# Attention and a quantised linear layer on one core: sums inverted on 128 partitions and spread by transfers, the division on GpSimd, both ends rearranged

## The chip, the cores and the metric

One core of one Trainium2 chip runs the whole kernel. The metric is the device time of one execution in microseconds. The kernel before took 457.84 us, the median of three runs (457.63, 457.84 and 462.5).

## The reference

The input x has 32 batches of 256 positions and 128 features. It is normalised along the features (xn). Two results are computed from xn and added to x.

```python
xn = _layernorm(x, axis=-1)
q = _rope(xn @ Wq.T + bq); k = _rope(xn @ Wk.T + bk); v = xn @ Wv.T + bv      # 16 heads of 8
attn = softmax(einsum('bhqd,bhkd->bhqk', q, k) / sqrt(8), axis=-1)
a = einsum('bhqk,bhkd->bhqd', attn, v).transpose(0, 2, 1, 3).reshape(B, S, D) @ Wo.T + bo
f = bf16((fp8(xn * sx) @ fp8(Wf * sw).T) / (sx * sw) + bf)                    # one scale for all of xn
out = x + a + f
```

The scale sx comes from the largest absolute value of all of xn, so the quantised layer of the first batch can't finish before all of x has been normalised.

## The kernel before, in words

**Batches, pairs, steps.** The 32 batches are worked on one after the other, four to a round of the loop, and each in eight steps s = 0 to 7. Two batches (an even one and the next odd one) are a pair, and the projections q and k are made for a pair at once. The engines run their own programs and meet at semaphores only. Each program calls its per-batch function with rising batch numbers, some batches ahead or behind the one that TensorE scores: "batch n, step s" below is TensorE's.

**TensorE (PE), one step.** For two of the 16 heads it computes the scores of batch n with keys on the partitions (ps_cols, L1047) and, for batch n + 1 or n + 2, the scores with queries on the partitions (ps_rows, L1021). Then it sums the values of two steps before (ps_values, L1078), and then does one side job through the single buffer ps_side: q0, q1, k0, k1 (halves of the projections of a pair four batches ahead), v0, v1, turn_maxima, turn_values, turn_heads and out. Two tables, EVEN and ODD, say which side job stands at which step of an even or an odd batch; FIRST_JOBS and the other tables say the same for the start.

**VectorE (DVE)** takes the row maxima of ps_rows (L894, once a step, two buffers), and does the part of side jobs that needs it: for turn_values the reciprocal of the sums (L904) and the multiplication into heads (L910), for out the addition of biases (L929, L930). At step 5 it scales xn of the batch before for the quantised layer (scale_x8).

**ScalarE (ACT)** takes the exponentials (L658, two buffers of ps_cols), copies ps_values to valuesT (copy_values, L705), and empties the other side jobs from ps_side.

The maxima and the sums ride along as a ninth column: v_pad holds ones, so ps_values gets, for every head, eight rows of values and one row of sums, with the positions along the free axis. turn_values puts the positions on the partitions (four transposes), DVE inverts 32 sums per partition and multiplies, turn_heads turns the result back (two transposes), and ACT copies it to headsT, which out multiplies with woT.

**GpSimd (POOL)**, per batch k: cut(k % 2, ...) takes q or k of a pair, applies the rotation (L512, L515, L518) and splits the result into two float16 parts (L525, L527, the last one signals low_cut); finish(k - 2) adds the two results (L584); add_bias(k - 1) is L555; quantise(k - 1) is L565 to L576. cut(0, ...) is q and stands in even k, cut(1, ...) is k and stands in odd k.

**SP** only issues transfers, from one list in order; where an entry waits, all behind it wait. For even k: load_xc(k + 4), store_parts(1, k + 2), load_shift(k), store_result(k - 3), load_stacks(k + 2), load_stacks(k + 3), store_parts(0, k + 4), load_shift(k + 1), store_result(k - 2). store_parts(c, k) waits for the low_cut of that pair, load_shift(k) for the turned maxima of batch k (four transfers, L424), load_stacks(k) for both stores of the pair and for the last reader of the buffer. PE's first scores of batch k wait for the first of the four transfers of load_shift(k), and the row scores of batch k, which begin at step 3 of batch k - 2, for load_stacks(k).

```python
if s % 2 == 0 and j == 0:
    pe.wait_ge(shift_loaded[s // 2][k % 2], (it * 2 + k // 2 + 1) * 16)
...
sp.wait_ge(low_cut, pair * 2 + c + 1)
...
cut(k % 2, it, k + 4 - k % 2)
```

## Time and profile before

| what | before |
|---|---|
| median of the runs | 457.84 us |
| the profiled execution's own time | 456.95 us |
| its span | 455.2 us |
| mean granted clock of TensorE | 0.964 |
| PE busy | 414.9 us (91%) |
| DVE busy | 399.3 us (88%) |
| ACT busy | 377.9 us (83%) |
| POOL busy | 315.2 us (69%) |

The span runs from the first to the last instruction that the profile shows, and the execution's time has 1.75 us around it. Matmuls overlap one another, so a busy PE is not a PE at its peak. SP has no busy time of its own: its transfers and its waits are listed apart.

### The profile page before, as it was taken

How to read it: one execution, taken by the hardware profiler on the slowest of the kernel's cores; microseconds unless marked ns; L12 is line 12 of the kernel's file. 1: busy time of each engine (PE TensorE's matmuls, PEld its weight loads, DVE VectorE, ACT ScalarE, POOL GpSimd, SP SyncE). 2: the span in 40 equal slices, each digit the busy share in tenths (PEclk: the TensorE clock that was granted, in tenths of full speed). 3: DMA queues.
4: the chain of work that ended last, by engine and by line, in shares of the span. 5: the costliest groups of instructions: out<-in, count | busy, mean ns of one | idle time of the engine just before them, and what ended most of it. 6: DMA issues, size and time to landing. Idle time of an engine off the chain costs nothing.

```text
span 455.2 us, 15152 instructions
## 1 busy us (share of the span) xinstructions
PE 414.9 (91%) x5006; PEld 178.4 (39%) x5006; DVE 399.3 (88%) x651; ACT 377.9 (83%) x814; POOL 315.2 (69%) x404
## 2 busy tenths in 40 slices
PE   3578988999999999999999999999999999999992
PEld 1244433443434343434444343434343444343331
DVE  5998998999999999999999999999999999999322
ACT  3788586898888988888888898888889999888870
POOL 5799673787777777777777777877777777633333
PEclk9995698999999999999999999999999999999996
DMA  7960412324242423233241424142424232320000
GB/s 206 284 187 7 134 55 70 109 70 130 73 141 73 140 70 110 75 99 110 70 129 69 139 70 126 57 130 70 139 70 140 72 116 75 89 67 14 14 13 23
DMA packets 69177, 43.60 MB, mean 96 GB/s; under 512 B 3731, under 2 KB 65686, under 8 KB 69142
## 3 DMA queue, kind: packets, MB, share of 16 engines
q1 hardware_dynamic: 68614, 42.88, 30.8%
q8 instruction: 21, 0.34, 0.3%
q10 hardware_dynamic: 528, 0.26, 0.2%
q14 instruction: 14, 0.11, 0.1%
HBM read 21.89 MB, written 17.30 MB: 86 GB/s over the span
## 4 chain that ended last, share of the span: by engine, by line
PE 74%; ACT 7%; DVE 7%; issue 5%; POOL 4%; DMA 1%; ACTq 0%; POOLq 0%
PE ps_values L1078 26%; PE ps_cols L1047 21%; PE ps_side L1103 7%; ACT probs L658 6%; PE ps_side L1108 4%; PE ps_side L1120 4%; PE ps_side L1148 4%; DVE maxima L894 3%; PE ps_side L1142 3%; DVE largest L794 2%; PE ps_rows L1021 2%; POOL xn L495 1%; PE ps_cols L982 1%; DMA xg<-in_L_attn_x 1%; ACT valuesT L705 1%
## 5 line engine op out<-in xcount | busy, mean ns | idle before, releaser
L894 DVE TENSOR_REDUCE maxima<-ps_rows 128x4 f16<-128x1024 f32 x256 | 305.2, 1225 | 18.0 <-PE ps_rows L1021 18.0
L658 ACT ACTIVATE probs<-ps_cols 128x512 f32<-128x512 f32 x512 | 278.0, 597 | 28.2 <-PE ps_cols L1047 24.9
L1078 PE MATMUL ps_values<-probs,v_pad 128*32 128x256 f32 x2048 | 163.8, 392 | 2.3 <-ACT valuesT L705 1.2
L1047 PE MATMUL ps_cols<-q_stack,k_stack 32*128 32x256 f16 x1024 | 131.7, 274 | 9.4 <-DVE maxima L894 2.0
L1021 PE MATMUL ps_rows<-k_stack,q_stack 32*128 32x256 f16 x1024 | 131.5, 280 | 1.7 <-DVE maxima L894 1.7
L1047 PEld LDWEIGHTS ps_cols<-q_stack,k_stack 32*128 32x128 f16 x1024 | 44.1, 92 | 89.2 <-ACT probs L658 43.8
L565 POOL TENSOR_SCALAR x_magic<-x_magic 128x256 f32<-128x256 f32 x32 | 13.0, 407 | 79.3 <-DVE x_magic L943 43.1
L1078 PEld LDWEIGHTS ps_values<-probs,v_pad 128*32 128x32 f32 x2048 | 41.1, 108 | 58.0 <-issue 57.2
L1021 PEld LDWEIGHTS ps_rows<-k_stack,q_stack 32*128 32x128 f16 x1024 | 43.1, 93 | 5.7 <-issue 3.3
L512 POOL TENSOR_TENSOR turned<-turned,table 128x512 f32<-128x512 f32 x32 | 40.7, 1273 | 6.2 <-ACT turned L676 5.8
L676 ACT ACTIVATE turned<-ps_side,bias_cols 128x256 f32<-128x256 f32 x64 | 30.3, 473 | 15.2 <-PE ps_side L1103 14.1
L518 POOL TENSOR_TENSOR rotated<-turned 128x512 f32<-128x512 f32 x32 | 40.8, 1276 | 2.5
L515 POOL TENSOR_TENSOR turned<-turned,table 128x512 f32<-128x512 f32 x32 | 40.9, 1279 | 0.0
L527 POOL TENSOR_TENSOR parts<-rotated,parts 128x512 f16<-128x512 f32 x32 | 37.0, 1157 | 2.7
L929 DVE SCALAR_TENSOR_TENSOR ffn<-ps_side,small,bf_rows 128x256 bf16<-128x256 f32 x32 | 15.5, 484 | 21.4 <-PE ps_side L1151 20.7
L584 POOL TENSOR_TENSOR result<-attn,ffn 128x256 f32<-128x256 f32 x32 | 21.6, 675 | 16.7 <-DVE attn L930 16.7
L555 POOL TENSOR_TENSOR x_bias<-xg,bo_rows 128x256 f32<-128x256 f32 x32 | 23.3, 727 | 5.3 <-DVE bo_rows L919 5.3
L571 POOL TENSOR_TENSOR x_sum<-x_clipped,x_magic 128x256 f32<-128x256 f32 x32 | 23.3, 728 | 4.8 <-POOL x_clipped L567 2.0
L1148 PE MATMUL ps_side<-woT,headsT 128*128 128x128 f32 x128 | 23.3, 305 | 2.9 <-POOL x L576 2.9
L576 POOL TENSOR_TENSOR x<-x_sum,x_magic 128x256 bf16<-128x256 f32 x32 | 23.4, 730 | 2.9 <-PE ps_side L1108 0.8
L525 POOL TENSOR_SCALAR parts<-rotated 128x512 f16<-128x512 f32 x32 | 19.8, 620 | 7.6 <-POOL rotated L518 7.6
L1148 PEld LDWEIGHTS ps_side<-woT,headsT 128*128 128x128 f32 x128 | 17.1, 194 | 15.9 <-ACT v_pad L696 5.8
(104 smaller groups left out, 444.0 us busy)
## 6 DMA issues: line engine op xcount, KB each, us to landing
q_stack<-scratch_q SPq DMA_DIRECT2D x32, 256.0 KB, 3.3
k_stack<-scratch_k SPq DMA_DIRECT2D x32, 256.0 KB, 3.7
scratch_q<-parts SPq DMA_DIRECT2D x16, 256.0 KB, 2.5
scratch_k<-parts SPq DMA_DIRECT2D x16, 256.0 KB, 2.5
out<-result SPq DMA_DIRECT2D x32, 128.0 KB, 1.8
xc<-xnT SPq DMA_DIRECT2D x14, 256.0 KB, 2.4
scratch_q<-parts SPq DMA_DIRECT2D x16, 128.0 KB, 2.2
scratch_k<-parts SPq DMA_DIRECT2D x16, 128.0 KB, 2.2
```

The costliest lines, as they stand in the source:

```text
L512: g.tensor_tensor(turned[:, c, 1, :].rearrange("p (two w) -> p two w", two=2), q[:, ::-1], table[:, T_SIN:T_SIN + 2 * SEQ].rearrange("p (t ...
L515: g.tensor_tensor(turned[:, c, 2, :].rearrange("p (two w) -> p two w", two=2), q, cos, ALU.mult)\
L518: g.tensor_tensor(rotated[:], turned[:, c, 1, :], turned[:, c, 2, :], ALU.add).then_inc(pool_rotated, 1)
L527: g.tensor_tensor(parts[:, c, :, 1], whole, parts[:, c, :, 0], ALU.subtract).then_inc(low_cut, 1)
L658: nc.scalar.activation(probs[:, h % 8, :], ps_cols[:, h % 2, :], ACT.Exp, scale=SCALE)\
L676: ins = nc.scalar.activation(turned[:, c, 0, two * SEQ:(two + 1) * SEQ], ps_side[:, 0:SEQ], ACT.Identity, bias=bias_cols[:, two, c:c + 1])
L894: v.tensor_reduce(to, ps_rows[u % 2][:], AX.X, ALU.max, negate=True).then_inc(rows_reduced, 1)
L1021: ins = mm(ps_rows[u % 2][:, j, half, :], q_stack[rows, buf, t, half * P:(half + 1) * P], k_stack[rows, buf, t, :], start=True, stop=True)
L1047: ins = mm(ps_cols[:, j, kt * SEQ:(kt + 1) * SEQ], k_stack[rows, buf, t, kt * P:(kt + 1) * P], q_stack[rows, buf, t, :], start=True, stop= ...
L1078: ins = mm(ps_values[32 * j:32 * j + 32, g * SEQ:(g + 1) * SEQ], v_pad[:, buf, kt, h, :], probs[:, h % 8, kt * SEQ:(kt + 1) * SEQ], start= ...
L1103: ins = mm(ps_side[b * P // 2:(b + 1) * P // 2, 0:SEQ], w[:, two * P // 2:(two + 1) * P // 2], columns[:, b * SEQ:(b + 1) * SEQ], start=Tr ...
L1148: mm(ps_side[:, half * P:(half + 1) * P], headsT[:, half * P:(half + 1) * P], woT[:], start=True, stop=True)
```

## The change

- **Values are never turned.** turn_values and turn_heads go. valuesT gets two buffers. SP gathers the 16 rows of sums of a batch out of valuesT onto 128 partitions of 32 (gather_sums), DVE inverts them (invert_sums, at step 4), SP stores the inverses to memory outside the chip's buffers (store_inverse) and loads them back spread over the rows of each head (load_factor, 8 rows of 512 to 128 partitions). GpSimd multiplies valuesT by them (scale_heads), in even k ahead of cut, in odd k behind it. The order of rows that results is matched by a woT in two halves, padded with zeros, so that out has four float32 matmuls where it had two.
- **out runs three batches behind** (it ran two behind), the program has one more batch at its end, and x_bias has two buffers. The side jobs have other steps; turn_maxima goes ahead of the values of its step.
- **SP's list** has the three new transfers of each batch and another order, shown below.
- **The start**: the statistics of x are taken in four groups (there were five), two more of the eight maxima of xn stand ahead of the first row maxima or among them, v0 and v1 of the first pair go earlier.
- **The end**: the last batch's x is scaled and its bias added earlier, and DVE makes the last result.

The core of the diff:

```diff
-STATS_OF = [slice(0, 4), slice(4, 16), slice(16, 32), slice(32, 48), slice(48, 64)]
+LOADS_OF = [slice(0, 4), slice(4, 16), slice(16, 32), slice(32, 48), slice(48, 64)]
+STATS_OF = [slice(0, 4), slice(4, 16), slice(16, 40), slice(40, 64)]
...
-EVEN = {0: ("k0", 4), 1: ("out", -2), 2: ("turn_values", -1), 4: ("turn_maxima", 1), 5: ("turn_heads", -1),
-        6: ("k1", 4), 7: ("v0", 2)}
-ODD = {0: ("v1", 1), 1: ("out", -2), 2: ("turn_values", -1), 4: ("turn_maxima", 1), 5: ("turn_heads", -1),
-       6: ("q0", 5), 7: ("q1", 5)}
+EVEN = {0: ("q1", 4), 1: ("out", -3), 4: ("turn_maxima", 1), 5: ("k0", 4), 6: ("k1", 4), 7: ("v0", 2)}
+ODD = {0: ("v1", 1), 1: ("out", -3), 4: ("turn_maxima", 1), 7: ("q0", 5)}
...
-LARGEST_OF = {(0, 0): 1, (0, 1): 2, (0, 3): 3, (0, 4): 4, (0, 5): 5, (0, 6): 6, (1, 0): 7}
+LARGEST_OF = {(-2, 4): 2, (-2, 7): 3, (0, 1): 4, (0, 3): 5, (0, 5): 6, (1, 0): 7}
...
+        scratch_inverse = nc.dram_tensor("scratch_inverse", [8, 2 * SEQ], F32, kind="Internal").ap()
...
+            def gather_sums(it, k):
+                if exists(it, k):
+                    sp.wait_ge(values_copied, batch(it, k) + 1)
+                    pass_wait(sp, sp_passed)
+                    if due(count := batch(it, k)):
+                        sp.wait_ge(sums_inverted, count)
+                        pass_wait(sp, sp_passed)
+                    sp.dma_start(sums[:], valuesT[HEAD:P:16, k % 2].rearrange("r (c w) -> r c w", w=32))\
+                      .then_inc(sums_gathered, 16)
+
+            def store_inverse(it, k):
+                if exists(it, k):
+                    sp.wait_ge(sums_inverted, batch(it, k) + 1)
...
+                    sp.dma_start(scratch_inverse.rearrange("r (c w) -> (r c) w", w=32), inverse[:])\
+                      .then_inc(inverse_stored, 16)
+
+            def load_factor(it, k):
+                if exists(it, k):
+                    sp.wait_ge(inverse_stored, (batch(it, k) + 1) * 16)
+                    pass_wait(sp, sp_passed)
+                    if due(count := batch(it, k)):
+                        sp.wait_ge(heads_ready, count)
+                        pass_wait(sp, sp_passed)
+                    src = scratch_inverse.rearrange("r (one w) -> r one w", one=1).to_broadcast([8, 16, 2 * SEQ])
+                    sp.dma_start(factor[:], src).then_inc(factor_loaded, 16)
...
                 for k in range(0, UNROLL, 2):
-                    if not (isinstance(it, int) and batch(it, k) == 0):
+                    begin = isinstance(it, int) and batch(it, k) == 0
+                    gather_sums(it, k - 2)
+                    if not begin:
                         load_xc(it, k + 4)
+                    store_inverse(it, k - 2)
                     store_parts(1, it, k + 2)
-                    if not (isinstance(it, int) and batch(it, k) == 0):
+                    if not begin:
                         load_shift(it, k)
+                    load_stacks(it, k + 2)
+                    store_result(it, k - 4)
+                    load_factor(it, k - 2)
+                    load_stacks(it, k + 3)
+                    gather_sums(it, k - 1)
+                    store_inverse(it, k - 1)
+                    load_shift(it, k + 1)
+                    store_parts(0, it, k + 4)
                     store_result(it, k - 3)
-                    load_stacks(it, k + 2)
-                    load_stacks(it, k + 3)
...
-                    store_result(it, k - 2)
+                    load_factor(it, k - 1)
...
+            def scale_heads(it, k):
+                if exists(it, k):
+                    pool.wait_ge(factor_loaded, (batch(it, k) + 1) * 16)
+                    pool.wait_ge(values_copied, batch(it, k) + 1)
+
+                    if due(count := side("out", it, k - 1)):
+                        pool.wait_ge(side_written, count)
+                    g.tensor_tensor(headsT[:], valuesT[:, k % 2], factor[:], ALU.mult).then_inc(heads_ready, 1)
...
             def body(it):
                 for k in range(UNROLL):
+                    if k % 2 == 0:
+                        scale_heads(it, k - 2)
                     cut(k % 2, it, k + 4 - k % 2)
...
-                    finish(it, k - 2)
+                    if k % 2:
+                        scale_heads(it, k - 2)
+                    finish(it, k - 3)
+                    quantise(it, k - 1)
                     add_bias(it, k - 1)
-                    quantise(it, k - 1)
...
-                    if due(count := side("turn_values", it, k - 1)):
-                        act.wait_ge(side_written, count)
-                    nc.scalar.copy(valuesT[:], ps_values[:]).then_inc(values_copied, 1)
+                    if due(count := batch(it, k) - 1):
+                        act.wait_ge(heads_ready, count)
+                    nc.scalar.copy(valuesT[:, k % 2], ps_values[:]).then_inc(values_copied, 1)
...
+            def invert_sums(it, k):
+                if exists(it, k):
+                    dve.wait_ge(sums_gathered, (batch(it, k) + 1) * 16)
+                    if due(count := batch(it, k) * 16):
+                        dve.wait_ge(inverse_stored, count)
+                    v.reciprocal(inverse[:], sums[:]).then_inc(sums_inverted, 1)
...
-                    pe.wait_ge(side_read, side("turn_heads", it, j))
+                    pe.wait_ge(heads_ready, batch(it, j) + 1)
                     pe.wait_ge(x8_ready, batch(it, j) + 1)
                     for half in range(2):
-                        mm(ps_side[:, half * P:(half + 1) * P], headsT[:, half * P:(half + 1) * P], woT[:],
-                           start=True, stop=True)
+                        for g in range(2):
+                            mm(ps_side[:, half * P:(half + 1) * P],
+                               headsT[:, g * SEQ + half * P:g * SEQ + (half + 1) * P], woT[:, g, :], start=g == 0,
+                               stop=g == 1)
```

## Rows read from the trace of the kernel before

**Rows 1.** The page's head: span, then each engine's busy us, share, instructions.

```profile
span 455.2 us, 15152 instructions
...
PE 414.9 (91%) x5006; PEld 178.4 (39%) x5006; DVE 399.3 (88%) x651; ACT 377.9 (83%) x814; POOL 315.2 (69%) x404
```

**Rows 2.** Busy us by stretch: length, PE, PEld, DVE, ACT, POOL, clock, DMA share, GB/s.

```profile
250.00:274.10 24.10, 23.41 (x308) 9.88 (x300) 22.43 (x29) 21.48 (x47) 18.02 (x22) 1.00 0.32 99
```

**Rows 3.** Timeline of PE (start, us, line): first scores of batches 2 and 28.

```profile
81.90 0.28 PE L1047 MATMUL ps_cols<-q_stack,k_stack 32*128 32x256 f16 x1
...
395.30 0.28 PE L1047 MATMUL ps_cols<-q_stack,k_stack 32*128 32x256 f16 x1
```

**Rows 4.** Timeline of GpSimd, one batch: cut to the next cut; idle before in brackets.

```profile
264.19 1.28 POOL L512 TENSOR_TENSOR turned<-turned,table 128x512 f32<-128x512 f32 x1
...
266.78 1.28 POOL L518 TENSOR_TENSOR rotated<-turned 128x512 f32<-128x512 f32 x1
...
270.10 0.68 POOL L584 TENSOR_TENSOR result<-attn,ffn 128x256 f32<-128x256 f32 x1
270.73 0.73 POOL L555 TENSOR_TENSOR x_bias<-xg,bo_rows 128x256 f32<-128x256 f32 x1
273.62 0.41 POOL L565 TENSOR_SCALAR x_magic<-x_magic 128x256 f32<-128x256 f32 x1 [2.17 <-DVE x_magic L943]
...
276.15 1.26 POOL L512 TENSOR_TENSOR turned<-turned,table 128x512 f32<-128x512 f32 x1
```

**Rows 5.** Waits of the SP queue: for whom, us in total, times, longest.

```profile
SPq L128 <- POOL parts L527: 131.0, 29, 7.6
```

**Rows 6.** Groups of instructions: busy us, mean ns, idle before and its releasers.

```profile
L1120 PE MATMUL ps_side<-table,valuesT 128*128 128x128 f32 x128 | 21.4, 291 | 0.9 <-DVE attn L930 0.9
...
L910 DVE TENSOR_TENSOR heads<-ps_side,inverse 128x256 f32<-128x256 f32 x32 | 13.6, 425 | 2.9
...
L686 ACT COPY headsT<-ps_side 128x256 f32<-128x256 f32 x32 | 11.9, 372 | 4.5 <-PE ps_side L1142 3.3
...
L904 DVE RECIPROCAL inverse<-ps_side 128x32 f32<-128x32 f32 x32 | 11.2, 349 | 2.3 <-PE ps_side L1120 2.3
...
L794 DVE TENSOR_REDUCE largest<-xnT 128x1 f32<-128x1024 f32 x8 | 9.7, 1208 | 0.0
```

**Rows 7.** Timeline of PE: the two kinds of matmul of one out.

```profile
277.86 0.71 PE L1148 MATMUL ps_side<-woT,headsT 128*128 128x128 f32 x4
278.41 0.28 PE L1151 MATMUL ps_side<-w8T,x 128*128 128x128 bf16 x2
```

**Rows 8.** Timeline of SP, behind the cut that ends at 270.1: issues and their us.

```profile
270.24 0.57 SPq L394 DMA_DIRECT2D scratch_k<-parts  x1
...
271.65 2.27 SPq L424 DMA_DIRECT2D q_stack<-max_rows  x4
...
274.98 0.37 SPq L409 DMA_DIRECT2D q_stack<-scratch_q  x1
275.46 0.44 SPq L413 DMA_DIRECT2D k_stack<-scratch_k  x1
```

**Rows 9.** Transfers: count, KB each, median us from issue to landing.

```profile
k_stack<-scratch_k SPq DMA_DIRECT2D x32, 256.0 KB, 3.7
...
out<-result SPq DMA_DIRECT2D x32, 128.0 KB, 1.8
xc<-xnT SPq DMA_DIRECT2D x14, 256.0 KB, 2.4
...
raw<-in_L_attn_Wv SPq DMA_DIRECT2D x1, 64.0 KB, 2.2
...
bf_rows<-in_L_ffn_bias SPq DMA_DIRECT2D x1, 64.0 KB, 4.2
```

**Rows 10.** Timeline of PE at the end: last values, and the last out.

```profile
440.90 1.83 PE L1078 MATMUL ps_values<-probs,v_pad 128*32 128x256 f32 x24
...
449.39 1.19 PE L1148 MATMUL ps_side<-woT,headsT 128*128 128x128 f32 x4 [2.93 <-POOL x L576]
```

More of the change, by code:

```diff
@@ L72, in plan_side_jobs @@
     at = {}
-    for n in range(-4, BATCH + 2):
+    for n in range(-4, BATCH + 3):
         for s in range(8):
@@ L465, in _ @@
             rounds(sp, body)
+            gather_sums(ROUNDS, -2)
+            store_inverse(ROUNDS, -2)
+            store_result(ROUNDS, -4)
+            load_factor(ROUNDS, -2)
+            gather_sums(ROUNDS, -1)
+            store_inverse(ROUNDS, -1)
+            load_factor(ROUNDS, -1)
             for k in (-3, -2, -1):
@@ L681, in side_job @@
                     ins = nc.scalar.copy(max_rows[:, j % 2, :], ps_side16[0:HEADS, 0:SEQ])
-                elif name == "turn_heads":
-                    if due(count := side("out", it, j - 1)):
-                        act.wait_ge(side_written, count)
-                    ins = nc.scalar.copy(headsT[:], ps_side[:, 0:SEQ])
                 else:
@@ L736, in _ @@
             rounds(act, body)
-            act_batch(ROUNDS, 0)
-            act_batch(ROUNDS, 1)
+            for k in range(3):
+                act_batch(ROUNDS, k)
         @block.vector
@@ L755, in begin, with take_stats @@
                 ins.then_inc(dve_step, 1)
-            def take_stats(group):
-                dve.wait_ge(rows_loaded[group], 16)
-                for i in range(STATS_OF[group].start, STATS_OF[group].stop):
+            def take_stats(first, last):
+                for i in range(first, last):
+                    for load, tiles in enumerate(LOADS_OF):
+                        if i == tiles.start:
+                            dve.wait_ge(rows_loaded[load], 16)
                     v.bn_stats(stats[:, i, :], xg[:, i, :]).then_inc(stats_ready, 1)
@@ L778, in take_rstd @@
                 n = tiles.stop - tiles.start
-                first, square, part, factor = (ps_values[:, 16 * i:16 * i + n] for i in range(4))
+                first, square, part, factor = (ps_values[:, 32 * i:32 * i + n] for i in range(4))
                 dve.wait_ge(root_ready, group + 1)
@@ L946, in dve_batch @@
             def dve_batch(it, k):
+                last = isinstance(it, int) and it == ROUNDS
+                if last and k == 0:
+                    scale_x8(it, k - 1)
                 for s in range(8):
@@ L949, in dve_batch @@
                     side_job(it, k, s)
-                    if s == 5:
+                    if s == 4:
+                        invert_sums(it, k - 1)
+                    if s == 5 and not last:
                         scale_x8(it, k - 1)
@@ L965, in _ @@
             rounds(dve, body)
-            dve_batch(ROUNDS, 0)
-            dve_batch(ROUNDS, 1)
+            for k in range(3):
+                dve_batch(ROUNDS, k)
         @block.tensor
```

142 lines of the change are left out of this document (70 added, 72 removed).

## The prediction, made before the changed kernel ran

> **What bounds the kernel now.** The busy shares of the page come first [rows 1]: three engines lie between 83% and 91%, so no total says which one sets the pace, and a microsecond taken off any of them need not show. One pair of batches in mid-run takes 24.1 us; in it the tensor engine is busy 23.41, the vector engine 22.43, the scalar engine 21.48, GpSimd 18.02 [rows 2]. The same pace holds everywhere: from batch 2 at 81.90 to batch 28 at 395.30 are 13 pairs, 24.1 each; before lie 82 us, behind 60 [rows 3]. PE, DVE and ACT hand each other two-deep buffers and advance step by step (24.1/16 = 1.5 us a step). GpSimd has some 6 us a pair to spare: in the timeline it idles 2.17 before x_magic [rows 4]. The SP queue's waits look harmless too: 131 us, nearly all for GpSimd's last cut instruction [rows 5]. That row is the one to keep: SP is one list in order, and whatever stands behind a store of parts waits for GpSimd's cut, whether it needs it or not.
>
> **The change, part by part.** *Removed per batch*: on DVE the reciprocal 0.35 and the multiplication 0.43; on ACT the copy 0.37; on PE four and two transposes, 21.4/32 = 0.67 for the four and half for the two [rows 6]. *Added*: four more matmul records in "out", 0.55 to 0.71 (those there now are 0.71 at 277.86, the bf16 ones starting 0.55 on) [rows 7], and a reciprocal on DVE, at most 0.35. DVE would need 22.43 - 2 x 0.78 + 2 x 0.35 = 21.6 a pair, PE about 0.8 less than now. So these engines alone would allow 23 us or slightly less, some 1 us a pair.
>
> *GpSimd* gets scale_heads, one 128x512 addition's worth: 1.28 [rows 4]. A VectorE multiplication of half the size takes 0.43 [rows 6], so GpSimd is 1.5 times slower. The Trainium skill (GPSIMD Engine Reference, Engine selection) puts GpSimd at about 2 times VectorE for operations with two inputs and says to use VectorE. By that the multiplication would be 1.70 and the loop below 26.4 instead of 26.0; the row of GpSimd itself is nearer and decides.
>
> *The order of waits* decides. For even k:
> - GpSimd, iteration k, begins with scale_heads(k-2), which waits for factor(k-2). Behind it stand cut(0,k+4), finish, quantise, add_bias, and in iteration k+1 cut(1,k+4).
> - SP, iteration k, issues load_factor(k-2) behind store_parts(1,k+2), which waits for cut(1,k+2), and behind load_shift(k), load_stacks(k+2) and store_result(k-4). The sums were inverted and stored long before; only the place in the list makes the factor late.
>
> That closes a loop of one turn per pair. GpSimd's half [rows 4]: scale_heads 1.28, cut 264.19 to 270.10 = 5.91, finish 0.63, quantise 273.62 to 276.15 = 2.53, add_bias 0.73, second cut 5.91: 17.0 us. SP's half [rows 8]: the cut ends at 270.10, stores of parts and four shifts are issued until 271.65 + 2.27 = 273.92, that is 3.8; two stack loads at 0.48 and a store of the result at about the same 0.5, with the gaps between them 0.3: the factor is issued 5.6 after the cut. Its landing is not in the trace. Lower end 2.4, the 256 KB xc load that stands alone; upper ends 3.7, the k_stack load issued right behind another of 256 KB, and 4.2, bf_rows, a load spread from one row [rows 9]. The factor follows 512 KB of stacks and 128 KB of result, so I take 3.3, near k_stack. The loop is 17.0 + 5.6 + 3.3 + 0.1 to wake GpSimd = 26.0 us; ends 24.7 (2.4, no gaps) and 26.9. What GpSimd still does between cut(1) and the next scale_heads (scale_heads of the odd batch, finish, quantise, bias: 5.2) lies inside SP's 8.9, so it hides nothing and then idles about 3.7 a pair. PE is held through the same list: batch k's first columns need load_shift(k), issued behind the same cut. The gain on PE, DVE and ACT thus goes into waiting. Price: 26.0 - 24.1 = 1.9 a pair.
>
> How often: the cuts go to pair 30, so batch 4 to batch 28 are 12 turns: +22.8 us (bounds +7 and +34).
>
> *SP's issues*: three more per batch, about 0.5 each, 1.5 x 32; those outside the loop (gather, store_inverse, the odd batch's load_factor) stand in SP's waiting time [rows 5] and cost nothing; without that cover they would add up to 3 us a pair.
>
> *Front.* Three of eight 1.21 us maxima of largest [rows 6] leave the stretch in which DVE alternates them with row maxima; the turned values of the first batch fall away with 0.67 + 0.35 + 0.43 = 1.4. At most -3.6 - 1.4 = -5, at least 0 (the stacks of batch 2 may land no earlier). I take -3. The memsets and the two extra tiny transposes lie in time in which DVE waits for the first rows.
>
> *End.* Behind batch 28 no cut runs and the loop opens; four batches without turning save about 0.8 each, -3. Then the last values: now from 440.90 + 1.83 = 442.73 to 449.39, 6.7 us, until "out" [rows 10]. New: copy 0.6, gather, reciprocal 0.35, store, load, scale_heads 1.28. For the transfers the rows give 1.8 (out) to 2.4 (xc) [rows 9]: 2 + 2 + 2.4 with 0.4 of wake-ups, 9.0; the longer "out" adds 0.6, a total of +3. The order that lets quantise and bias go first removes GpSimd's wait of 2.93 there, which is already in the 6.7. Sum of the end: 0 (bounds -3 and +4).
>
> **Sum**: -3 + 22.8 + 0 = +20. The profiled execution took 456.95 for its span of 455.2; the median shown is 457.84, 0.9 more. Against the median that is 478.
>
> **Rivals.**
> 1. *The factor comes in time* (the other side). If load and list together took under 5.2 us behind the cut, GpSimd would never wait, and the next loop is the one through load_shift: 17.0, to the first shift's issue 1.55 (270.10 to 271.65), landing between 0.6 (its issue) and 1.8 (out), say 1.2, then two PE steps, 3.0, and the longer out 0.6, until "out" frees headsT for scale_heads: 23.3 a pair. -3 - 9.6 + 0 gives 445 (442 to 452). For it: three full engines are relieved. Against: the issues alone take 5.3. It decides from a loop under 24.1, 1.9 below my sum. Chance 0.12.
> 2. *No change*: loop 24.1 to 24.7, the landing at or below its lower end; 455 to 462. Chance 0.08.
> 3. *The factor load runs on half the DMA engines*, its source being 8 rows. 128 KB land in 1.8, 256 KB in 2.4, so 256 KB stream in some 1.2; doubled, +1.2 a turn, +14: 492. For it: bf_rows, spread from one row, took 4.2 for 64 KB where raw from Wv took 2.2. Against: bf_rows was issued behind the large x loads. The Trainium skill (DMA: Bandwidth & Descriptors, Why a DMA increments its semaphore by 16 and not by 1) says that a transfer goes to the largest number of engines up to 16 that divides the slowest dimension of both sides, here 8. No row here shows it apart from the queue. Chance 0.08.
>
> **Numbers.** The forecast keeps 0.72: the order of both lists is plain, what can fail is the size. Slower by over 1% (about what a measurement of this kernel can tell from no change): 0.72 + 0.08 = 0.80; within 1%: 0.08; faster: 0.12. Loop bounds alone give 462 to 489; with rival 3 and half of rival 2 the range is 459 to 492, which leaves out rival 1 and the tails.
>
> **What would show it.** Right: GpSimd's scale_heads waits 3 to 4 us for DMA factor in every second batch and not in the other; starts of that group 26 apart; PE idles about 2 us once a pair, ahead of ps_cols, for the shift; DVE and ACT shares fall below 85%; from batch 28 on batches take about 11. Wrong in size: the factor lands outside 2.4 to 4.2 behind its issue. Wrong in mechanism: scale_heads waits for PE's out or not at all, and the pair is 23 to 24.

## The result, and the profile after

The changed kernel takes 511.9 us against 459.8 of the kernel before in the same comparison, 1.110 times as long (95% interval 1.098 to 1.123). The forecast was 478, the range 459 to 492: the side was right, the time lies above the range, and the loss is two and a half times the one forecast. The profiled execution has a span of 506.3 us, 51.1 more than before. One execution in four of the changed kernel, of sixteen rows and of small factor, and two of shift first, ran in a slower state, which the ratios leave out and the medians keep.

The page's head, and the first line of the chain that ended last (shares of the span by engine), of the changed kernel, then that line of the kernel before:

```profile
span 506.3 us, 15195 instructions
...
PE 426.9 (84%) x4946; PEld 176.8 (35%) x4946; DVE 416.5 (82%) x612; ACT 364.7 (72%) x781; POOL 356.4 (70%) x437
...
POOL 29%; PE 19%; issue 14%; DMA 12%; SPq 12%; DVE 10%; ACT 3%; POOLq 1%; DVEq 0%; ACTq 0%
```

```profile
PE 74%; ACT 7%; DVE 7%; issue 5%; POOL 4%; DMA 1%; ACTq 0%; POOLq 0%
```

Against [rows 1] no engine but GpSimd (70% for 69%) is fuller in share, and the chain, which was TensorE's for 74%, now runs over GpSimd, transfers and SP's issues: a program that waits. Where it waits, by GpSimd's own waits (us in total, times, longest):

```profile
POOL headsT L637 <- DMA factor<-scratch_inverse: 82.1, 17, 6.7
```

The clearest ruler for the stages is ACT's copy of a batch's values, once a batch. Its timeline for batches 4 and 28, in the changed kernel and in the one before:

```profile
125.36 0.61 ACT L767 COPY valuesT<-ps_values 128x512 f32<-128x512 f32 x1
...
458.22 0.61 ACT L767 COPY valuesT<-ps_values 128x512 f32<-128x512 f32 x1
```

```profile
121.18 0.61 ACT L705 COPY valuesT<-ps_values 128x512 f32<-128x512 f32 x1
...
410.27 0.61 ACT L705 COPY valuesT<-ps_values 128x512 f32<-128x512 f32 x1
```

So the 51.1 us are: up to batch 4, +4.2; twelve pairs at 27.74 instead of 24.09, +43.8; behind batch 28, 48.1 instead of 44.9, +3.1. One pair in the loop, first GpSimd (start, us; idle before it in brackets), then SP:

```profile
270.64 1.16 POOL L578 TENSOR_TENSOR parts<-rotated,parts 128x512 f16<-128x512 f32 x1
271.76 1.32 POOL L637 TENSOR_TENSOR headsT<-valuesT,factor 128x512 f32<-128x512 f32 x1
...
276.37 0.73 POOL L606 TENSOR_TENSOR x_bias<-xg,bo_rows 128x256 f32<-128x256 f32 x1
282.47 1.27 POOL L637 TENSOR_TENSOR headsT<-valuesT,factor 128x512 f32<-128x512 f32 x1 [5.37 <-DMA factor<-scratch_inverse]
...
299.57 1.31 POOL L637 TENSOR_TENSOR headsT<-valuesT,factor 128x512 f32<-128x512 f32 x1
```

```profile
271.90 0.57 SPq L399 DMA_DIRECT2D scratch_k<-parts  x1
272.52 0.60 SPq L400 DMA_DIRECT2D scratch_k<-parts  x1
273.31 2.29 SPq L429 DMA_DIRECT2D q_stack<-max_rows  x4
275.99 0.38 SPq L414 DMA_DIRECT2D q_stack<-scratch_q  x1
276.49 0.43 SPq L418 DMA_DIRECT2D k_stack<-scratch_k  x1
277.27 0.39 SPq L471 DMA_DIRECT2D out<-result  x1
277.86 0.65 SPq L464 DMA_DIRECT2D factor<-scratch_inverse  x1
```

The loop reads straight off these two: from the even multiplication to the end of the cut of k 17.1 us (282.47 to 299.57, where the odd multiplication starts without waiting), from the cut's end to the factor's issue 6.1 (271.76 to 277.86), from the issue to the next even multiplication 4.6 (277.86 to 282.47). Together 27.8. Over the 13 turns between 100 and 455 us the last part has a median of 4.6 (4.2 to 5.2). The multiplication of the odd batch waits for nothing.

TensorE is held by the same list. Its first columns of a batch wait for the shift, and behind that stall the granted clock is at the lower of its two levels, 1.2 instead of 2.4 GHz, for about 3.4 us in this pair (granted 0.50 from 276.5 to 278.0 us; an f16 score matmul takes 0.39 instead of 0.27). TensorE's timeline, then the pair's busy time by engine (length, PE, PEld, DVE, ACT, POOL, granted clock, DMA share, GB/s):

```profile
275.24 0.39 PE L1121 MATMUL ps_cols<-q_stack,k_stack 32*128 32x256 f16 x1 [2.21 <-DMA q_stack<-max_rows]
```

```profile
264.28:291.92 27.64, 24.98 (x307) 9.81 (x306) 24.50 (x27) 20.87 (x46) 20.66 (x25) 0.94 0.36 106
```

Against [rows 2], DVE is busier, 24.50 against 22.43, although it lost two operations and got one. That is a second finding, taken up with the last experiment.

### The profile page after: what moved, and what is told of

It is laid out like the page before. It is cut to its first block, busy times and chain, and to the rows that moved or that the text cites. A ratio compares the mean times of both kernels' runs of the same rounds, so it can differ in the third digit from the quotient of the medians.

```text
span 506.3 us, 15195 instructions
## 1 busy us (share of the span) xinstructions
PE 426.9 (84%) x4946; PEld 176.8 (35%) x4946; DVE 416.5 (82%) x612; ACT 364.7 (72%) x781; POOL 356.4 (70%) x437
## 4 chain that ended last, share of the span: by engine, by line
POOL 29%; PE 19%; issue 14%; DMA 12%; SPq 12%; DVE 10%; ACT 3%; POOLq 1%; DVEq 0%; ACTq 0%
DVE maxima L959 6%; DMA factor<-scratch_inverse 6%; PE ps_values L1152 6%; PE ps_cols L1121 6%; POOL rotated L569 5%; POOL turned L563 5%; POOL turned L566 5%; SPq L429 3%; POOL parts L578 3%; PE ps_side L1212 3%; POOL parts L576 2%; ACT probs L725 2%; DMA sums<-valuesT 2%; PE ps_side L1177 2%; POOL x_sum L622 2%
## 5 line engine op out<-in xcount | busy, mean ns | idle before, releaser
L959 DVE TENSOR_REDUCE maxima<-ps_rows 128x4 f16<-128x1024 f32 x256 | 303.2, 1218 | 26.4 <-PE ps_rows L1095 25.4
L1121 PE MATMUL ps_cols<-q_stack,k_stack 32*128 32x256 f16 x1024 | 150.8, 281 | 46.1 <-DMA q_stack<-max_rows 19.1
L1152 PE MATMUL ps_values<-probs,v_pad 128*32 128x256 f32 x2048 | 172.4, 406 | 0.2
L1095 PE MATMUL ps_rows<-k_stack,q_stack 32*128 32x256 f16 x1024 | 148.2, 284 | 3.7 <-DVE maxima L959 3.6
L1121 PEld LDWEIGHTS ps_cols<-q_stack,k_stack 32*128 32x128 f16 x1024 | 47.1, 93 | 167.4 <-ACT probs L725 78.6
L637 POOL TENSOR_TENSOR headsT<-valuesT,factor 128x512 f32<-128x512 f32 x32 | 41.2, 1287 | 91.0 <-DMA factor<-scratch_inverse 82.1
L1212 PE MATMUL ps_side<-woT,headsT 128*128 128x128 f32 x256 | 42.1, 314 | 7.5 <-POOL headsT L637 6.0
L1095 PEld LDWEIGHTS ps_rows<-k_stack,q_stack 32*128 32x128 f16 x1024 | 45.4, 93 | 8.1 <-DVE maxima L959 5.7
L1212 PEld LDWEIGHTS ps_side<-woT,headsT 128*128 128x128 f32 x256 | 35.8, 217 | 23.3 <-issue 15.1
L578 POOL TENSOR_TENSOR parts<-rotated,parts 128x512 f16<-128x512 f32 x32 | 37.3, 1167 | 2.7
L1012 DVE TENSOR_SCALAR x_magic<-x_scaled 128x256 int32<-128x256 int32 x32 | 28.9, 903 | 1.1
L1009 DVE TENSOR_SCALAR x_scaled<-xnT,small 128x256 f32 (+1 forms) x32 | 24.3, 759 | 2.0 <-POOL x_sum L622 2.0
```

What stands on the lines that cost most here:

```text
L578: g.tensor_tensor(parts[:, c, :, 1], whole, parts[:, c, :, 0], ALU.subtract).then_inc(low_cut, 1)
L637: g.tensor_tensor(headsT[:], valuesT[:, k % 2], factor[:], ALU.mult).then_inc(heads_ready, 1)
L959: v.tensor_reduce(to, ps_rows[u % 2][:], AX.X, ALU.max, negate=True).then_inc(rows_reduced, 1)
L1095: ins = mm(ps_rows[u % 2][:, j, half, :], q_stack[rows, buf, t, half * P:(half + 1) * P], k_stack[rows, buf, t, :], start=True, stop=True)
L1121: ins = mm(ps_cols[:, j, kt * SEQ:(kt + 1) * SEQ], k_stack[rows, buf, t, kt * P:(kt + 1) * P], q_stack[rows, buf, t, :], start=True, stop= ...
L1152: ins = mm(ps_values[32 * j:32 * j + 32, g * SEQ:(g + 1) * SEQ], v_pad[:, buf, kt, h, :], probs[:, h % 8, kt * SEQ:(kt + 1) * SEQ], start= ...
```

## The experiments

All twelve in one table; the edits below it are shortened. "Batch 4" is the start of that batch's copy of values, "pair" a twelfth of the time from there to batch 28's, "end" what remains of the span; ratios with their 95% intervals. Each ratio is to the kernel before in the same comparison, so it compares kernels better than the median does.

| kernel | us | ratio to before | batch 4 | pair | end |
|---|---|---|---|---|---|
| before (medians of all comparisons) | 456 to 460 | 1 | 121.2 | 24.09 | 44.9 |
| changed | 511.9 | 1.110 [1.098, 1.123] | 125.4 | 27.74 | 48.1 |
| factor first | 536.1 | 1.172 [1.166, 1.178] | 128.8 | 29.47 | 54.1 |
| two factors | 544.5 | 1.193 [1.188, 1.198] | 129.3 | 30.01 | 53.5 |
| sixteen rows | 508.3 | 1.118 [1.112, 1.123] | 125.3 | 27.34 | 49.1 |
| start alone | 455.5 | 0.9979 [0.9960, 0.9999] | 119.7 | 24.12 | 44.9 |
| shift first | 510.8 | 1.109 [1.104, 1.115] | 126.7 | 28.17 | 48.2 |
| shift and factor first | 506.6 | 1.111 [1.106, 1.117] | 128.8 | 27.22 | 48.4 |
| two buffers | 509.2 | 1.119 [1.112, 1.126] | 127.5 | 27.41 | 48.6 |
| no transfers | 458.4 | 1.005 [1.001, 1.008] | 119.0 | 24.18 | 46.5 |
| small factor | 482.7 | 1.054 [1.050, 1.058] | 124.0 | 25.90 | 46.3 |
| scale behind cut | 477.1 | 1.045 [1.039, 1.052] | 123.8 | 25.13 | 48.3 |
| readiness | 467.8 | 1.022 [1.017, 1.028] | 121.1 | 24.63 | 50.3 |
| scale_x8 early (on the kernel before) | 495.9 | 1.086 [1.080, 1.092] | 125.4 | 27.11 | 43.9 |

**Factor first, two factors.** If only the factor's place in the list counted, issuing it earlier should give the loss back.

```
 store_parts(1, it, k + 2)
+load_factor(it, k - 2)
 if not begin:
     load_shift(it, k)
 load_stacks(it, k + 2)
 store_result(it, k - 4)
-load_factor(it, k - 2)
```

> One line moved in SP's list: load_factor(k-2) stands directly behind store_parts(1,k+2), ahead of the four shifts, the two stack loads and the result's store. Theory 'list' (the pair's length is the loop cut, SP's entries up to the factor, landing, scale_heads): the factor is issued 1.5 us behind the cut instead of 6.1, lands inside the 5.2 us that GpSimd still works, the wait of 5 us per pair for it goes, and the next loop is the one through the shift (17.1 + 1.5 + 0.7 + about 1.2 + 3.6 = 24.1); 12 turns at 27.7 - 24.1 less: about 468 us. Rival 'GpSimd' (the pair is long because GpSimd has 2.6 us more work and slows VectorE's scaling of x from 0.6 to 1.7 us): pair stays near 27, 505 us or more.

In the second, `factor` has two halves and `load_factor(k-2)` stands between `store_inverse(k-2)` and `store_parts(1, k+2)`.

> Two buffers for factor, and load_factor(k-2) right behind store_inverse(k-2), ahead of store_parts(1,k+2), so that it waits for no cut at all. Theory 'list': no wait for the factor in either batch; the shift is issued 1.5 us behind the cut, the pair 23.4 to 24, about 462 us. If it stays above 24.1 although no wait for the factor is left, the loop through the shift and out's single headsT, or VectorE's slower scaling, sets the pace. Rival 'GpSimd': 505 or more.

Both became slower still: a miss. GpSimd's waits, of the first and of the second kernel:

```profile
POOL headsT L637 <- PE ps_side L1216: 106.7, 17, 8.0
```

```profile
POOL headsT L637 <- PE ps_side L1216: 114.5, 17, 8.8
```

The factor is no longer what the even multiplication waits for; it is out, which must have read headsT. Out is late because TensorE is. In the first kernel's list, TensorE's timeline and GpSimd's:

```profile
283.91 0.60 SPq L400 DMA_DIRECT2D scratch_k<-parts  x1
284.76 0.62 SPq L464 DMA_DIRECT2D factor<-scratch_inverse  x1
285.58 2.28 SPq L429 DMA_DIRECT2D q_stack<-max_rows  x4
```

```profile
288.73 0.39 PE L1121 MATMUL ps_cols<-q_stack,k_stack 32*128 32x256 f16 x1 [3.08 <-DMA q_stack<-max_rows]
```

```profile
294.97 1.27 POOL L637 TENSOR_TENSOR headsT<-valuesT,factor 128x512 f32<-128x512 f32 x1 [6.99 <-PE ps_side L1216]
```

What stands ahead of the shift now makes the shift late: the factor's issue and, in the second kernel, its wait for the inverse to land in front of the parts. TensorE's stall grew from 2.2 to 3.1 us and its mean clock fell to 0.90 and 0.89. One late transfer was exchanged for another in the same list. The loop that rules now adds up too, and it is the one that the prediction's rival 1 put at 23.3: in the first kernel, on average, 17.2 from the even multiplication to the end of the second cut, 6.4 from there to TensorE's first columns, and 5.9 until out is done and GpSimd goes on, 29.5 a pair (in the second 17.2, 6.8 and 5.9).

**Sixteen rows** tests the forecast's third rival, that a source of 8 rows halves the DMA engines.

```
-scratch_inverse [8, 2 * SEQ]; one store of the inverse
+scratch_inverse [16, 2 * SEQ]; the inverse stored twice
-.to_broadcast([8, 16, 2 * SEQ])
+.to_broadcast([16, 8, 2 * SEQ])
```

> The order of the changed kernel, but the inverses are stored twice, in 16 rows, and the factor is loaded from 16 rows spread over 8 partitions each instead of 8 rows over 16. Theory 'half the engines': the factor lands some 1.2 us sooner behind its issue (3.4 instead of 4.6), the loop is shorter by that, 13 turns: about 497 us. Rival 'queue' (the landing is long since it stands behind 512 KB of stacks and 128 KB of result): the landing stays at 4.6 and the time within 3 us of the changed kernel's.

A pair is 0.4 us shorter, not 1.2, and the kernel's time can't be told from the changed kernel's (the intervals of the ratios overlap). The landing itself did move. The factor's issue and its multiplication in a typical turn:

```profile
219.66 0.59 SPq L465 DMA_DIRECT2D factor<-scratch_inverse  x1
```

```profile
223.50 1.27 POOL L638 TENSOR_TENSOR headsT<-valuesT,factor 128x512 f32<-128x512 f32 x1 [5.06 <-DMA factor<-scratch_inverse]
```

From issue to use are 3.84 here; over 13 turns the median is 3.9 and the mean 4.1, against 4.6 and 4.7 in the changed kernel. The list grew by 0.2 on average, the second store of the inverse in it, which leaves the 0.4. The Trainium skill (DMA: Bandwidth & Descriptors, Why a DMA increments its semaphore by 16 and not by 1) would put the spread on 16 engines here instead of 8. The fall of 0.6 to 0.8 agrees with it in direction and is half or more of the 1.2 that rival 3 gave; most of the landing of 4.6 is something else.

**Start alone.** The edits of statistics, root and maxima at the start, made to the kernel before.

```
-STATS_OF = [0:4, 4:16, 16:32, 32:48, 48:64]
+LOADS_OF = [0:4, 4:16, 16:32, 32:48, 48:64]
+STATS_OF = [0:4, 4:16, 16:40, 40:64]
-LARGEST_OF = {(0, 0): 1, (0, 1): 2, (0, 3): 3, ...
+LARGEST_OF = {(-2, 4): 2, (-2, 7): 3, (0, 1): 4, ...
```

> The kernel before with the start's statistics in four groups and the eight maxima of xn at the new places, nothing else. My term for the start: three maxima of 1.21 us leave the serial stretch, 0 to -3.6 us; if the second stacks' loads end last there, nothing. Rival: the larger groups deliver the third group's rstd 1.3 us later to GpSimd, which normalises the rest, and the start gets longer by about that.

0.9 us less, 0.2%; the interval just leaves out no change. It is the only version here with a ratio below 1.

**Shift first, shift and factor first, two buffers.** After the first two misses the theory was three coupled loops, with TensorE's stall at the centre. So the shift was taken from behind GpSimd's cut.

```
+if not begin:
+    load_shift(it, k)
 store_inverse(it, k - 2)
 store_parts(1, it, k + 2)
-if not begin:
-    load_shift(it, k)
```

> The changed kernel with one move: the four transfers of load_shift(k) stand ahead of SP's wait for the inverse of k-2 and ahead of the even pair's store_parts, instead of behind both. load_factor(k-2) keeps its place behind the stacks and the result. Theory 'three loops' (the stall of TensorE once a pair comes from the shift standing behind GpSimd's cut, and the halved clock comes from that stall): the waits of ps_cols for max_rows (19.1 us in 10 of them) go, the granted clock stays up in the loop, and SP's list behind the cut shortens by the four issues and what stood behind them, about 1.6 to 2.3 us, so the pair falls from 27.7 to 25.4 - 26.1 and twelve turns give back 19 to 28 us: 480 to 493 us, with GpSimd still waiting some 3 to 4 us a pair for the factor. Rival 'only TensorE's stall counts': the pair falls to TensorE's own 23.5 to 24.5, 456 to 470 us. Rival 'the shift is hidden' (GpSimd's own work behind the cut sets the pair): within 4 us of the changed kernel.

In the next, `load_factor(k-2)` moves directly behind `store_parts(1, k+2)` as well.

> As the run before, and load_factor(k-2) also directly behind the even pair's store_parts, so that neither the shift nor the factor stands behind the other. With one factor buffer it still waits for the multiplication of k-3, which GpSimd does 1.3 us behind the cut. Theory 'three loops': factor issued about 1.5 us behind the cut's end, landed 4.6 later; GpSimd has 5.3 us of other work there, so it waits 1 us instead of 5.4 and the pair comes to 23.2 to 24.5: 455 to 470 us; no wait of ps_cols for max_rows. Theory 'the factor's early place is itself the harm' (as the two runs with the factor moved were slower than the changed kernel): 510 us or more again. Theory 'GpSimd's operations beside VectorE's set the pair': 485 or more with no long wait left anywhere.

In the third, `factor` and `headsT` have two halves besides.

> As the run before, with two factor tiles and two headsT tiles, so that load_factor(k-2) does not wait for the multiplication of k-3, and that multiplication does not wait for the output matmuls of k-4. Theory 'three loops': with no stall of TensorE the out matmuls are in time and the single tiles cost little; 0 to 8 us less than the run before, 452 to 468 us. Rival 'single tiles were the coupling': 10 us or more less than the run before, which then stays above 475.

No ratio differs clearly from the changed kernel's 1.110. What the theory of three loops expected missed in all three; of the rivals, "within 4 us of the changed kernel" in the first run had the number, and "485 or more" in the second had it too, but long waits were left. TensorE's waits for max_rows are gone and the pair is about what it was. In the last two TensorE waits for the k stack instead, 35.5 and 37.3 us in 15 waits each; of the first of them:

```profile
PE ps_cols L1121 <- DMA k_stack<-scratch_k: 35.5, 15, 4.0
```

The list of the first of the three, whose trace is of an execution of 514.9 us, the longest of its four:

```profile
273.63 2.26 SPq L429 DMA_DIRECT2D q_stack<-max_rows  x4
276.17 0.34 SPq L451 DMA_DIRECT2D scratch_inverse<-inverse  x1
276.96 0.59 SPq L399 DMA_DIRECT2D scratch_k<-parts  x1
...
281.55 0.65 SPq L464 DMA_DIRECT2D factor<-scratch_inverse  x1
```

The shift is ready only when the next batch's maxima are turned, 1.1 us ahead of the cut's end at 274.75; ahead of the parts it now delays them by 2.2. From the cut's end to the factor's issue are 6.8 us instead of 6.1. In the two-buffer kernel the shift stands ahead too, the parts go out 3.7 behind the cut (295.91 to 299.58), and the factor 5.2 behind it and 4.8 ahead of its multiplication. The formula of the section above, 17.1 plus list plus landing, gives 28.4 and 27.1 for these two turns; the mean pairs are 28.17 and 27.41. In these three the loop was the forecast's again: moves inside the list only traded its items. In shift and factor first the factor stands ahead of the stacks and the result, and its landing is still 4.3.

**No transfers** takes the loop out altogether.

```
-    dve: invert_sums(it, k - 1)
-    sp: gather_sums, store_inverse, load_factor (all)
-    pool.wait_ge(factor_loaded, (batch(it, k) + 1) * 16)
-    g.tensor_tensor(headsT[:], valuesT[:, k % 2], factor[:], ALU.mult)
+    g.tensor_tensor(headsT[:], valuesT[:, k % 2], valuesT[:, k % 2], ALU.mult)
```

> The changed kernel without the way of the sums: gather, reciprocal, store of the inverse, load of the factor and the waits for them are left out; GpSimd multiplies valuesT by itself instead of by the factor (so the output is not the normalised one, the multiplication costs the same). All else as in the changed kernel. Theory 'factor' (the three transfers and GpSimd's wait for the last of them are the whole of the loop's loss): 452 to 464 us, a pair at 23.3 to 24.2. Theory 'SP's list' (the shift and the k stack come late for TensorE because of the order in which SP issues, with or without the sums): 475 to 495, with a stall of ps_cols once a pair. Theory 'GpSimd beside VectorE' (scale_x8 1 us longer a batch, GpSimd 2.6 us longer a pair): 470 or more with no long stall anywhere.

458.4 us, and the pair is back at 24.18. ACT's copies of batches 4 and 28, and a pair's busy times (columns as above), of this kernel:

```profile
118.95 0.61 ACT L754 COPY valuesT<-ps_values 128x512 f32<-128x512 f32 x1
...
409.07 0.61 ACT L754 COPY valuesT<-ps_values 128x512 f32<-128x512 f32 x1
```

```profile
264.06:288.22 24.16, 23.55 (x307) 9.65 (x306) 22.75 (x25) 20.75 (x46) 20.41 (x25) 1.00 0.32 98
```

Two things follow. The way of the sums costs the whole loss: 6.4 of 118.95 to 125.36 at the front, 42.7 in the loop, 1.6 at the end. And without it the kernel is no faster than before: the rearrangement that takes transposes from TensorE, two operations from DVE and a copy from ACT gives nothing even when its price is waived. PE and DVE stand at 23.55 and 22.75, as full as in [rows 2].

Rival 1's loop, through the shift and out, can be read here without the factor. The shift's issue and the even multiplication that closes a turn, of which the multiplication ahead of it began at 252.62:

```profile
271.02 2.27 SPq L429 DMA_DIRECT2D q_stack<-max_rows  x4
```

```profile
276.78 1.04 POOL L624 TENSOR_TENSOR headsT<-valuesT 128x512 f32<-128x512 f32 x1 [1.88 <-PE ps_side L1201]
```

From 252.62 to the end of the second cut at 269.56 are 16.9 us, to the shift's issue 1.5, and to the end of out and the next multiplication 5.8: together 24.2, the pair that was measured. TensorE waits only 0.16 us for this shift, so the loop is just as long as what TensorE takes anyway. With the even multiplication ahead of the cut, a faster factor could not have brought the pair below that.

**Small factor** keeps every wait and issue and takes the volume away.

```
-sp.dma_start(factor[:], src)
+sp.dma_start(factor[0:8], scratch_inverse)
 (GpSimd multiplies valuesT by itself)
```

> The changed kernel with the same list of issues and the same waits, but load_factor brings the 8 rows into 8 partitions once (16 KB) instead of into 128 partitions (256 KB), and GpSimd multiplies valuesT by itself (the factor is loaded and not read). It tells the volume of the spread from the waits of the chain. Theory 'factor' with the landing as its price: the landing falls from 4.6 to about 2 us, the pair from 27.7 to about 25.1, 480 us. Theory 'SP's list': within 6 us of the changed kernel's 505 to 512. If the volume also delays the k stack and the shift: below 470.

482.7 us, 25.90 a pair, near what the theory "factor" had (480 and 25.1). Its issue on SP and its multiplication on GpSimd, in a typical turn:

```profile
213.67 0.29 SPq L463 DMA_DIRECT2D factor<-scratch_inverse  x1
```

```profile
216.36 1.04 POOL L636 TENSOR_TENSOR headsT<-valuesT 128x512 f32<-128x512 f32 x1 [3.69 <-DMA factor<-scratch_inverse]
```

Even 16 KB take 2.7 us from issue to use in this place (the median of 11 turns, 2.4 to 3.0); 256 KB take 4.6. So the volume is about 1.9 of the landing, and the multiplication is 0.23 shorter (1.04 for 1.27). The pair fell by 1.84 and not by the whole 2.1, as the multiplication waits for out instead in two of the loop's turns (3.6 us each). The remaining 2.7 stay even for the small transfer.

**Scale behind cut** keeps all transfers and moves one instruction on GpSimd.

```
-if k % 2 == 0:
-    scale_heads(it, k - 2)
 cut(k % 2, it, k + 4 - k % 2)
 ...
-if k % 2:
-    scale_heads(it, k - 2)
+scale_heads(it, k - 2)
```

> The changed kernel with one move on GpSimd: the multiplication of the even batch's values stands behind the cut of q in the same step instead of ahead of it (as that of the odd batch does already), so that GpSimd has 5.7 us of other work while the factor lands. SP's list is as in the changed kernel. Theory 'factor' (GpSimd standing still for the factor ahead of the cut is the loop): no wait of headsT for the factor over 1 us, GpSimd's pair falls to 21 to 22 us of work, TensorE sets the pair at 23.4 to 24.5, 453 to 468 us, and no stall for max_rows since the cut of k ends earlier. Theory 'SP's list': GpSimd is no longer late, but the shift and k stack still are; 480 to 505. Theory 'GpSimd beside VectorE': 470 or more without long waits.

477.1 us; the ratio falls from 1.110 to 1.045, and of the 51.1 us by which the span had grown 32.7 come back, with SP's list untouched. The group of the multiplication (count, busy us, mean ns; idle before and whom it waited for):

```profile
L637 POOL TENSOR_TENSOR headsT<-valuesT,factor 128x512 f32<-128x512 f32 x32 | 40.6, 1270 | 21.7 <-PE ps_side L1213 8.9 <-PE ps_side L1184 6.6 <-DMA factor<-scratch_inverse 6.2
```

82 us of waiting for the factor have become 6, and those stand behind batch 28. This is the cause shown from the other side: not that the factor was late, but that the cut of the next pair stood behind it. The time is 9 us above that theory's upper end; TensorE still waits 7.9 us for the shift, and the pair is 25.13. The number alone would also fit the third theory, GpSimd beside VectorE; but x_scaled and x_magic take only 0.49 and 0.31 us on average here, and the next run, with 0.52 and 0.32, has shorter pairs.

**Readiness** adds to the last the order of SP's list by readiness: parts and shift ahead of the wait for the reciprocal.

```
+store_parts(1, it, k + 2)
+if not begin:
+    load_shift(it, k)
 store_inverse(it, k - 2)
-store_parts(1, it, k + 2)
-if not begin:
-    load_shift(it, k)
```

> The run with the multiplication behind the cut, and in SP's list of the even step store_parts(1) and the shift ahead of store_inverse instead of behind it, so that neither stands behind VectorE's reciprocal. In the run before this one TensorE still waited 0.6 to 1.2 us a pair for the shift, and a pair took 25.1 us. Theory 'the chain of the sums is what holds the loop, by what stands behind it': no wait for max_rows left, a pair at 23.8 to 24.4, 458 to 466 us. Rival 'VectorE is now the bound' (its operations 23.6 us a pair and the single idles around them): the pair stays at 24.8 or more, 472 us or more. Rival 'the factor gets late instead': a wait of headsT for the factor of 1 us or more returns, 470 to 490.

467.8 us, between the expectations. A typical pair is 24.1 to 24.3 now (copies at 218.67 and 242.73), but one pair takes 27.2 and one 25.4, and TensorE waits for the k stack instead:

```profile
PE ps_cols L1118 <- DMA k_stack<-scratch_k: 5.7, 6, 1.9
```

The last rival's sign returned as well: GpSimd waits 13.4 us for the factor, in five waits of which the longest is 5.6, all but one of 0.7 from batch 26 on. The end, 50.3, is the longest but for the first two runs. Why those two pairs stumble was not tried, since the run without transfers had shown no time below that of the kernel before.

**scale_x8 early** is made on the kernel before, for DVE's 24.50. In the changed kernel DVE's x_scaled and x_magic take 0.76 and 0.90 us on average; before they took 0.35 and 0.29. Their groups, in the changed kernel and before:

```profile
L1012 DVE TENSOR_SCALAR x_magic<-x_scaled 128x256 int32<-128x256 int32 x32 | 28.9, 903 | 1.1
L1009 DVE TENSOR_SCALAR x_scaled<-xnT,small 128x256 f32 (+1 forms) x32 | 24.3, 759 | 2.0 <-POOL x_sum L622 2.0
```

```profile
L940 DVE TENSOR_SCALAR x_scaled<-xnT,small 128x256 f32 (+1 forms) x32 | 11.0, 345 | 0.0
L943 DVE TENSOR_SCALAR x_magic<-x_scaled 128x256 int32<-128x256 int32 x32 | 9.4, 294 | 1.1
```

```
-if s == 5:
+if s == (5 if isinstance(it, int) and batch(it, k) < 2 else 1):
     scale_x8(it, k - 1)
```

> The kernel before with one move on VectorE: the two operations of scale_x8 stand in step 1 of a batch, where GpSimd is in the midst of its cut, instead of in step 5, where it stands still waiting for them. Theory 'GpSimd's two-input operations slow VectorE's operations beside them': x_scaled and x_magic take 0.6 to 0.9 us each instead of 0.35 and 0.29 as they do in the changed kernel, 1 us more on VectorE a batch, and as VectorE is busy 22.4 of 24.1 us a pair there, the pair rises to 24.6 - 26: 463 to 480 us. Rival 'they are long in the changed kernel for another reason' (the transfers): they stay at 0.35 and 0.29 and the time stays within 3 us. Rival 'VectorE has room': they lengthen and the time stays within 4 us of the kernel before.

Both operations lengthen, to 0.74 and 0.48 on average, but the time, 495.9 us, is above every expectation. DVE and GpSimd in this kernel:

```profile
263.01 1.12 DVE L940 TENSOR_SCALAR x_scaled<-xnT,small 128x256 f32 x1
264.17 0.64 DVE L943 TENSOR_SCALAR x_magic<-x_scaled 128x256 int32<-128x256 int32 x1
```

```profile
262.82 1.17 POOL L527 TENSOR_TENSOR parts<-rotated,parts 128x512 f16<-128x512 f32 x1
```

GpSimd's operation ends at 263.99 and DVE's, begun meanwhile, at 264.13. The changed kernel's DVE shows the same beside its GpSimd rows at 270.64 and 271.76, which end at 271.80 and 273.08:

```profile
270.65 1.30 DVE L1009 TENSOR_SCALAR x_scaled<-xnT,small 128x256 f32 x1
271.99 1.24 DVE L1012 TENSOR_SCALAR x_magic<-x_scaled 128x256 int32<-128x256 int32 x1
```

Each ends 0.15 us behind the GpSimd operation. So the DVE operation is not slow, it is held until GpSimd's is over. It goes the other way as well. Where x_magic begins just ahead of GpSimd's operation on one input, it keeps its 0.29 to 0.30, and GpSimd's takes 0.68 to 0.73 instead of 0.62, as here behind an x_magic from 277.37 to 277.67:

```profile
277.45 0.68 POOL L525 TENSOR_SCALAR parts<-rotated 128x512 f16<-128x512 f32 x1 [0.27 <-POOL rotated L518]
```

The mean lengthening is only some 0.6 us a batch here; the rest of the 39 us is that step 1 already holds the two operations of out, and TensorE then waits for the maxima (43.6 us in 58 waits, 2.0 us before). How much each of the two takes was not separated.

## Why the prediction was right in its side and wrong in its size

- *The mechanism* held: a loop once a pair through GpSimd's even multiplication, SP's list behind the cut, and the factor's landing. Removing it (no transfers) and opening it (scale behind cut) are the proof. As forecast, even multiplications wait for the factor and odd ones do not, PE idles about 2 us for the shift in seven of the twelve pairs (1.9 to 2.4), and DVE and ACT fall to 82% and 72%. The sizes are not as forecast: the waits in the loop are 4.9 to 5.9 us for 3 to 4, turns of the loop 27.7 apart for 26, and the factor lands 4.6 behind its issue, outside the 2.4 to 4.2 that the prediction named as the sign of a wrong size.
- *GpSimd's half*, 17.0: measured 17.1. The multiplication takes 1.29 us on average, as the row of GpSimd's own addition had it [rows 4]. The Trainium skill's factor of 2 over VectorE (GPSIMD Engine Reference, Engine selection), from which 1.70 was estimated, is not what this row shows; it is 1.5. The same sum of attn and ffn took 0.43 on DVE for the last batch and 0.68 on GpSimd for the others, 1.6 times.
- *SP's half*, 5.6: measured 6.1. Shifts were over 3.8 behind the cut as forecast; the stacks, the result and the gaps between them took 2.3 instead of 1.8.
- *The landing* is the first term that failed: 3.3 with bounds 2.4 and 4.2 and 0.1 to wake, measured 4.6. I took it from the medians of other transfers [rows 9], near k_stack's 3.7. The runs take the 4.6 apart only in part: 16 rows for the source instead of 8 took off 0.6 to 0.8, the place ahead of the stacks and the result about 0.4, and 16 KB for 256 about 1.9. So about half of the 1.2 that the term missed is rival 3's, which the sum left out, and the rest stays open. Together list and landing are 1.7 a pair too low; times 12, 21 of the 31 us missed.
- *The front*, -3: measured +4.2. The edits themselves did about what was said (119.7 in start alone and 119.0 in no transfers, against 121.2). What was left out is that the first factors close the same loop before batch 4: the first one was used 5.9 us behind its issue, and GpSimd had stood idle 6.7. The loop was counted in 12 pairs and begins earlier; 7 of the 31 us.
- *The end*, 0: measured +3.1. The three transfers behind the last values cost what was said: 10.0 from there to the last out against 9.7 forecast. The four batches without turning saved nothing: their copies of values are 11.05, 11.25 and 9.93 apart, before 11.09, 11.38 and 10.06.
- *The relief of the engines* failed with it: "PE about 0.8 less", and 23 us a pair without the loop. No transfers gives 24.18, with PE's busy time no lower than before. Removing work from engines that hand each other buffers step by step did not shorten the step, and DVE lost part of its relief to GpSimd: 1.0 us a batch in the changed kernel, 0.5 in no transfers (x_magic 0.77).
- *Rival 1* (445 us) needed its loop at 23.3. No transfers shows it at 24.2, even with a multiplication 0.23 shorter: the shift takes 1.95 us from issue to use (271.02 to 272.97) where 1.2 was taken. Behind a stall of TensorE, in factor first, the same loop is 29.5.
- *Rival 3* (half the engines, 492) was nearest in number, partly by luck: sixteen rows gave 0.6 to 0.8 of its 1.2 us of landing and 0.4 a pair, 5 us of the 14 that it asked.
- *The bounds*: front and loop came out beyond their upper ends and the end near its own, though each had bounds from rows. The loop's were other transfers' landings, the front's knew nothing of the loop, and the end's counted the busy time taken from engines as time saved.

What stays open: what holds the pair at 24.1 to 24.3 where both loops are open, in most pairs of the readiness run (TensorE is busy 23.55 of 24.06 there, DVE 22.16), the longer end of that run, and what makes up the 2.7 us that even a small factor takes. TensorE's lower clock behind its stall costs it about 1.4 us in the changed kernel (from 275.24 to 280.27 for two steps, 3.7 in no transfers at full clock) but hides in GpSimd's loop, which adds up without it.

## What to carry to other kernels

An instruction that waits for a transfer, put at the head of an engine's list, makes everything behind it wait as well: here for 4.9 to 5.9 us a pair, and behind a cut of 5.9 us there was no such wait left in the loop. As long as that multiplication stood ahead of the cut, moving issues about in SP's single list changed which transfer was late, not that one was; behind the cut, the same kind of move took the ratio from 1.045 to 1.022. So first find the consumer that stands still, and give it other work. When a loop is opened, add up the next one before counting the gain. Before relieving several coupled engines, take the price of the relief away on the chip: if the kernel is no faster then, the price need not be bargained over.

## What the runs showed of the hardware

- DVE's x_scaled and x_magic, which read and write SBUF alone, stand still while GpSimd runs an operation with two inputs that began ahead of them, and end 0.15 us behind it: 0.34 became up to 1.30 us. Begun first, x_magic holds up GpSimd (0.62 became 0.68 to 0.73). The reductions from PSUM, L959, stay at 1.22. The Trainium skill (SBUF — State Buffer, SBUF: two separate sides) says that GpSimd and a DVE operation that needs the shared pair of ports exclude each other by a lock, and that the later one blocks wholly. The rows agree.
- The kernel before avoided this unseen: its GpSimd stood idle waiting for exactly those two operations [rows 4].
- A transfer of 16 KB behind parts, shift, two stacks and a result took 2.7 us to be usable (median of 11), 256 KB from 8 rows 4.6, and 256 KB from 16 rows 3.9 (medians of 13).
